# Value blocks of the last attention computed in the second feed-forward, a subtraction on VectorE, and softmax weights turned by matmuls with diagonals

## The edit

Three parts. (1) Value blocks 0 to 7 of the last attention are projected earlier: five in the second feed-forward, one before and two after the query projection of the second attention; their weights are loaded earlier, and the query weights later. The fp32r halves for blocks 2 to 10 are gone, and all blocks are projected in fp32. The load of the last feed-forward's down weights waits for the fourth product of the last attention too. (2) In the second feed-forward VectorE subtracts the second largest logit, ahead of each tile's mix. (3) In the first attention GpSimd writes diagonals of the reciprocals, and an fp32 matmul of the unscaled weights with a diagonal turns and scales at once.

```diff
 l0_attention, gpsimd:
                     eng.wait_ge(rec, i + 1)
+                    after(eng, tr_a, i - 1)
                     for r in range(4):
-                        to = prob[:, i % PLACES, r, :]
-                        last = nc.gpsimd.tensor_scalar(to, to, rinv[:, i, r:r + 1], 1.0, ALU.mult, ALU.mult)
+                        last = nc.gpsimd.tensor_scalar(diag[:, i % 2, r, :], ident[:], rinv[:, i, r:r + 1], 1.0, ALU.mult, ALU.mult)
 l0_attention, tensor:
-                                m = nc.tensor.transpose(ps[:, TR + n, nb * D + mb * P:nb * D + (mb + 1) * P],
-                                                        prob[:, i % PLACES, n * KB + mb, nb * P:(nb + 1) * P], ident[:])
+                                m = nc.tensor.matmul(ps[:, TR + n, nb * D + mb * P:nb * D + (mb + 1) * P],
+                                                     prob[:, i % PLACES, n * KB + mb, nb * P:(nb + 1) * P],
+                                                     diag[:, i % 2, n * KB + mb, :], start=True, stop=True)
 l1_ffn, vector:
+                def less_second(t):
+                    for half in range(2):
+                        l = lg[:, t, half * HALF:(half + 1) * HALF, :]
+                        nc.vector.tensor_tensor(l, l, m2[:, t, :].unsqueeze(1).broadcast_to([P, HALF, O]), ALU.subtract).then_inc(dm, 1)
                 two_largest(0)
                 two_largest(1)
+                less_second(0)
                 mix(0)
+                less_second(1)
                 mix(1)
 l1_ffn, gpsimd:
-                for t in range(T):
-                    eng.wait_ge(tm, 2 * t + 1)
-                    for half in range(2):
-                        l = lg[:, t, half * HALF:(half + 1) * HALF, :]
-                        nc.gpsimd.tensor_tensor(l, l, m2[:, t, :].unsqueeze(1).broadcast_to([P, HALF, O]), ALU.subtract).then_inc(dm, 1)
 l1_ffn, tensor:
                 for n in range(CTILES // VFILL):
                     values_turn(n)
+                for b in range(EARLY3_IN_L1):
+                    values3_early_tensor(b)
 l2_attention, tensor:
+                for b in range(EARLY3_IN_L1, EARLY3 - 2):
+                    values3_early_tensor(b)
                 ln_tensor(eng, 4)
                 xnT_ready(eng, 4)
-                eng.wait_ge(vt_cp, CTILES // VFILL)
                 project(QU, xnT, a2_wq)
+                for b in range(EARLY3 - 2, EARLY3):
+                    values3_early_tensor(b)
 l2_ffn, gpsimd:
-                weights3_rest(gs.eng)
-                context3_rest(gs.eng, FIRST3)
                 for b in range(KEYS3_BETWEEN):
                     keys3_gpsimd(gs, b)
-                    context3_rest(gs.eng, b + SLOTS3)
 l2_ffn, scalar:
-                weights3_round(eng)
-                context3_round(eng, FIRST3)
                 for b in range(KEYS3_BETWEEN):
                     keys3_scalar(ss, b)
-                    context3_round(eng, b + SLOTS3)
 l3:
+        EARLY3 = 8
-        a3_in = load(4, sem("a3_weights"), (a3_wk, d["a3_wk"]), (a3_wv, d["a3_wv"]), (a3_wq, d["a3_wq"]))
-        a3_out_in = load(5, sem("a3_out_weights"), (a3_wo, d["a3_wo"]), order=0)
+        a3_in = load(3, sem("a3_weights"), (a3_wk, d["a3_wk"]), (a3_wv, d["a3_wv"]))
+        a3_out_in = load(5, sem("a3_out_weights"), (a3_wo, d["a3_wo"]), (a3_wq, d["a3_wq"]), order=0)
-        def project3(to, b, w, w_high, w_low):
-
-            if FIRST3 <= b <= LAST3:
-                nc.tensor.wait_ge(rests3, RESTS3 + parts3_step(b))
+        def project3(to, b, w):
             for kb in range(KB):
-                if FIRST3 <= b <= LAST3:
-                    m = three(to, (x3_h[b % SLOTS3][:, kb, :], ctxT_r[:, kb, columns3(b)]), (w_high[:, kb, :], w_low[kb]), kb == 0, kb == KB - 1)
-                else:
-                    m = nc.tensor.matmul(to, ctxT[:, kb, columns3(b)], w[:, kb, :], start=kb == 0, stop=kb == KB - 1)
+                m = nc.tensor.matmul(to, ctxT[:, kb, columns3(b)], w[:, kb, :], start=kb == 0, stop=kb == KB - 1)
             return m
+        EARLY3_BANKS = (5, 6, 5, 6, 5, 6, 0, 1)
+
+        def values3_early_tensor(b):
+
+            if b == 0:
+                nc.tensor.wait_ge(*a3_in)
+                nc.tensor.wait_ge(vt_cp, CTILES // VFILL)
+            after(nc.tensor, v3_cp, b - 1)
+            project3(ps[:, EARLY3_BANKS[b], :], b, a3_wv).then_inc(v3m, 1)
 keys3_tensor:
-            if b < CTILES - LATE:
+            if EARLY3 <= b < CTILES - LATE:
                 values3_tensor(b, V3B)
 sync, before the loads of layers_done 6.5:
                     sp.wait_ge(v3_cp, CTILES)
+                    sp.wait_ge(A3_PRODUCTS, EARLY3 // 2)
```

More of the change, by code:

```diff
@@ L88, in build @@
         xnT = sb("xnT", [P, KB, TOK])
-        with nc.sbuf_tensor("ctxT", [P, KB, CT], F32) as ctxT:
-            pass
-        ctxT_r = sb("ctxT_r", [P, KB, CT], F32R)
+        ctxT = sb("ctxT", [P, KB, CT])
         ident = sb("ident", [P, P])
@@ L224, in l0_attention @@
             prob, probT = wide([PLACES, 4, D]), wide([TURNED_PLACES, 2, KB, D])
+            diag = wide([2, 4, P])
             table_in = take([4])
@@ L385, in build @@
         EXPERT_ROUNDED, EXPERT_PARTS, VECTOR_PARTS = sem("experts_rounded"), sem("experts_rests"), sem("vector_parts")
-        SPLIT3_PARTS = 11
         def experts(name, k, weights, down, take_in, take, small_after, NB, E, act_scale, biased, done, blocks_done, between,
@@ L725, in l3_ffn @@
             return experts("m3", 7, (wab, first), (w2, second), take, carve(C, SPLIT_WORDS, C_WORDS), 6.5, NB, 9, 1.0, False, 1, 16, None,
-                           carve(C_r, 0, SPLIT_WORDS), (17 + SPLIT3_PARTS, 16 + SPLIT3_PARTS, 3), True)
+                           carve(C_r, 0, SPLIT_WORDS), (17, 16, 3), True)
         def l1_attention():
@@ L949, in l1_attention @@
             return tensor, scalar, vector, gpsimd
+        EARLY3_IN_L1 = 5
         def l1_ffn():
@@ L1060, in gpsimd @@
                 ln_gpsimd(gs, 3)
-                eng.wait_ge(*b_in)
-                for t in range(T):
-                    eng.wait_ge(tm, 2 * t + 1)
-                    for half in range(2):
-                        l = lg[:, t, half * HALF:(half + 1) * HALF, :]
-                        nc.gpsimd.tensor_tensor(l, l, m2[:, t, :].unsqueeze(1).broadcast_to([P, HALF, O]), ALU.subtract).then_inc(dm, 1)
             def scalar(ss):
@@ L1077, in scalar @@
                     nc.scalar.activation(p2[:, t, :], gap[:, t, :], ACT.Sigmoid, scale=-1.0).then_inc(pm, 1)
+                for b in range(EARLY3_IN_L1):
+                    values3_early_scalar(ss, b)
                 for t in range(T):
@@ L1508, in scalar @@
                 eng = ss.eng
+                for b in range(EARLY3_IN_L1, EARLY3 - 2):
+                    values3_early_scalar(ss, b)
                 ln_scalar(eng, 4)
+                values3_early_scalar(ss, EARLY3 - 2)
                 eng.wait_ge(kint, QU + 1)
@@ L1515, in scalar @@
                 last.then_inc(qp, 1)
+                values3_early_scalar(ss, EARLY3 - 1)
                 eng.wait_ge(zeroed, 3)
@@ L1833, in l2_ffn @@
             return tensor, scalar, vector, gpsimd
-        A3_QUERIES = sem("a3_queries")
+        A3_QUERIES, A3_PRODUCTS = sem("a3_queries"), sem("a3_products")
         H3, G3 = 16, 4
@@ L1840, in build, with a3_val @@
         W3 = carve(B, 0, B_WORDS)
-        a3_wk, a3_wv, a3_wq, a3_wo = W3([KB, G3 * P]), W3([KB, G3 * P]), W3([KB, H3 * P]), W3([H3, D])
-        a3_in = load(4, sem("a3_weights"), (a3_wk, d["a3_wk"]), (a3_wv, d["a3_wv"]), (a3_wq, d["a3_wq"]))
-        a3_out_in = load(5, sem("a3_out_weights"), (a3_wo, d["a3_wo"]), order=0)
+        EARLY3 = 8
+        a3_wk, a3_wv, early_val, a3_wo = W3([KB, G3 * P]), W3([KB, G3 * P]), W3([EARLY3, G3 * P]), W3([H3, D])
+        a3_in = load(3, sem("a3_weights"), (a3_wk, d["a3_wk"]), (a3_wv, d["a3_wv"]))
         assert W3.at[0] - H3 * D == A3_LATE_AT
         K3 = carve(C, 0, C_WORDS)
-        a3_kT, a3_val = K3([G3, CT]), K3([CTILES, G3 * P])
+        a3_kT, a3_wq, late_val = K3([G3, CT]), K3([KB, H3 * P]), K3([CTILES - EARLY3, G3 * P])
+        a3_out_in = load(5, sem("a3_out_weights"), (a3_wo, d["a3_wo"]), (a3_wq, d["a3_wq"]), order=0)
+        def a3_val(b):
+            return early_val[:, b, :] if b < EARLY3 else late_val[:, b - EARLY3, :]
         a3_qT = K3([BATCH, H3, ROWS])
@@ L1854, in build @@
         w3_ok = VECTOR_PARTS
[L1857 to L1873, removed]
         def columns3(b):
             return slice(b * P, (b + 1) * P)
[L1878 to L1889, removed]
-            for kb in range(KB):
-                last = nc.gpsimd.tensor_tensor(wv_l[kb], a3_wv[:, kb, :], wv_h[:, kb, :], ALU.subtract)
-            last.then_inc(rests3, 1)
-        def context3_round(eng, b):
-            if FIRST3 <= b <= LAST3:
-                after(eng, v3m, b - SLOTS3 + 1 if b - SLOTS3 >= FIRST3 else 0)
```

(36 more changed lines are left out.)

## What the kernel has to compute

```python
# layer 0 attention, on chunks of 16 rows:
ret = einsum('bmn,bcn->bcm', softmax(einsum('bdm,bdn->bmn', qh, kh) * scale), vh)
# layer 1 feed-forward: 8 experts, for every token and every output its two largest router logits
logits = (h @ router_w.T + router_b).reshape(T, O, E)
w, sel = top_k(softmax(logits), 2); w = w / sum(w)
final = einsum('te,teo->to', c, einsum('th,eoh->teo', h, expert_w) + expert_b)
# layer 2: attention with 16 heads of 16, and a feed-forward with ternary weights
gate = silu(bit_linear(x, gate_w, gate_b)); val = bit_linear(x, val_w, val_b)
out = bit_linear(gate * val, out_w, out_b)
# layer 3 attention: 16 query heads, 4 key heads of 128
k = rms_norm(context @ Wk, k_norm_w); v = context @ Wv
```

## Where the time went without the edit

| | us |
|---|---|
| median of 3 runs | 572.21 (569.32 to 574.33) |
| the profiled execution | 573.97 |
| its span, slowest core | 572.2 (cores 562.4 to 572.2) |
| busy PE / PEld / DVE / ACT / POOL | 450.6 / 308.3 / 365.3 / 278.6 / 258.1 |
| first attention, units in the loop (17 to 43 us): PE busy | 25.0 of 26.0 |
| second feed-forward, 186 to 206 us: PE / DVE busy, PE clock | 7.9 / 19.8 of 20.0, 0.67 |
| start of the second attention, 216 to 240 us: PE / DVE busy, PE clock | 10.2 / 10.2 of 24.0, 0.66 |
| third feed-forward, 364 to 376 us: PE / POOL busy | 10.4 / 11.3 of 12.0 |
| same, 376 to 400 us: PE / DVE / POOL busy | 20.4 / 22.1 / 18.7 of 24.0 |
| same, 400 to 426 us: PE busy | 23.4 of 26.0 |

### Its profile

The page is one execution under the profiler, slowest core; times in us unless marked ns, Lnnn a source line. Parts: engine busy times, 40 slices in busy tenths (PEclk is TensorE's granted clock), DMA queues, the critical chain, the costliest instruction groups (busy, mean ns, idle before and its releaser), DMA issues.

```text
span 572.2 us, 8893 instructions; the slowest of 8 cores (562.4 to 572.2 us)
## 1 busy us (share of the span) xinstructions
PE 450.6 (79%) x3241; PEld 308.3 (54%) x3241; DVE 365.3 (64%) x749; ACT 278.6 (49%) x574; POOL 258.1 (45%) x304
## 2 busy tenths in 40 slices
PE   1997999988578284577888748697989899957996
PEld 0553788855433132123433434465649589847895
DVE  3345677765889984588998935869423254036776
ACT  1675364534300320699898846466652455123451
POOL 3555265322203500188787734878662200033782
PEclk9999899988789757577665766899999957986998
DMA  7990000049100006899999983000250130000000
GB/s 218 302 301 10 0 1 1 2 141 302 73 1 1 0 0 207 320 161 178 189 165 175 183 134 147 0 1 1 78 235 2 27 139 1 1 0 1 1 2 19
DMA packets 74707, 53.19 MB, mean 93 GB/s; under 512 B 69829, under 2 KB 70901, under 8 KB 72616
## 3 DMA queue, kind: packets, MB, share of 16 engines
q1 hardware_dynamic: 74664, 52.63, 37.5%
HBM read 35.58 MB, written 0.26 MB: 63 GB/s over the span
## 4 chain that ended last, share of the span: by engine, by line
PE 48%; DVE 22%; POOL 9%; issue 8%; DMA 8%; ACT 4%; SPq 1%; POOLq 0%; DVEq 0%
PE ps L382 11%; DMA arena_c<-arena_b 4%; PE ps L2170 3%; POOL arena_b L1432 3%; DMA arena_b<-arena_b 3%; PE ps L1243 3%; PE ps L2132 2%; PE ps L2178 2%; PE ps L671 2%; PE ps L1312 2%; PE ps L331 2%; PE ps L2150 2%; DVE xn L169 2%; PE ps L1112 2%; PE ps L1104 1%
## 5 line engine op out<-in xcount | busy, mean ns | idle before, releaser
L1481 DVE TENSOR_SCALAR_CACHE_REDUCE arena_a<-ps,arena_c 128x1024 bf16<-128x1024 f32 x64 | 84.1, 1314 | 11.2 <-PE ps L1567 5.2
L1530 ACT ACTIVATE arena_a<-ps,arena_c 128x1024 f32<-128x1024 f32 x64 | 76.7, 1198 | 1.2 <-DVE arena_a L1481 1.2
L382 PE MATMUL ps<-arena_c_r 128*128 128x256 f32 (+1 forms) x378 | 70.4, 330 | 0.9 <-DVE arena_c_r L563 0.9
L1567 PE MATMUL ps<-arena_c 128*128 128x512 bf16 x128 | 55.2, 538 | 14.1 <-ACT arena_a L1530 12.0
L382 PEld LDWEIGHTS ps<-arena_c_r 128*128 128x128 f32 x378 | 55.5, 208 | 6.0 <-DVE arena_c_r L563 1.1
L150 POOL TENSOR_SCALAR var_e<-bn_mv 128x2 f32<-128x2 f32 x8 | 1.5, 191 | 112.4 <-DVE bn_mv L162 112.4
L1432 POOL TENSOR_SCALAR arena_b<-arena_a,arena_c 128x1024 f16<-128x1024 f32 x32 | 35.8, 1119 | 3.3 <-POOL arena_c L1427 0.4
L1432 POOL TENSOR_SCALAR arena_b<-arena_a 128x1024 f16<-128x1024 f32 x32 | 33.4, 1044 | 2.5
L1581 PEld LDWEIGHTS ps<-arena_c 128*128 128x128 f16 x512 | 28.9, 102 | 3.8 <-issue 3.2
L1581 PE MATMUL ps<-arena_c 128*128 128x16 f16 x512 | 30.6, 172 | 0.0
L461 POOL TENSOR_TENSOR arena_b_r<-arena_a,arena_b_r 128x512 fp32r<-128x512 f32 x16 | 21.2, 1327 | 20.4 <-ACT arena_b_r L451 19.6
(11 more groups left out here) (324 smaller groups left out, 1113.0 us busy)
## 6 DMA issues: line engine op xcount, KB each, us to landing
arena_a<-in_m_wa SPq DMA_DIRECT2D x1, 2176.0 KB, 9.1
arena_a<-in_m_wb SPq DMA_DIRECT2D x1, 2176.0 KB, 13.9
arena_b<-in_m_w SPq DMA_DIRECT2D x1, 2176.0 KB, 8.1
ctxT<-in_ctxT SPq DMA_DIRECT2D x1, 2048.0 KB, 12.4
arena_a<-in_m_wa SPq DMA_DIRECT2D x1, 2048.0 KB, 18.1
arena_a<-in_m_wb SPq DMA_DIRECT2D x1, 2048.0 KB, 23.8
arena_a<-in_m_w SPq DMA_DIRECT2D x1, 2048.0 KB, 28.7
arena_a<-in_ctx SPq DMA_DIRECT2D x1, 2048.0 KB, 10.4
```

Of the source, the lines that this page charges most:

```text
L382: m = nc.tensor.matmul(to, a, b, start=start and n == 0, stop=stop and n == 2, **kw)
L1481: nc.vector.tensor_scalar(scaled, score(i, half), nsq[:, j, h:h + 1], start, ALU.mult, ALU.min, accum_out=bias[:, i % 2, half:half + 1]).t ...
L1530: nc.scalar.activation(part(n, half, ex), score(n, half), ACT.Exp, scale=sq[:, j, h:h + 1], bias=bias[:, n % 2, half:half + 1], accum_out= ...
L1567: m = nc.tensor.matmul(score(n, half)[:, b * BANK:(b + 1) * BANK], a2_qT[:, h, j * P:(j + 1) * P], a2_kT[:, h // 2, (2 * half + b) * BANK: ...
```

## Measured

Faster: a run takes 0.8% less time than it did.

| | before | after |
|---|---|---|
| median, us | 571.83 (567.33 to 582.28, 20 executions) | 566.39 (563.56 to 570.65, 20 executions) |
| ratio | | 0.992, interval 0.990 to 0.994 |
| profiled execution / its span, us | 573.97 / 572.2 | 565.6 / 563.7 (cores 560.2 to 563.7) |

The median is 5.4 us lower; by the ratio the kernel is 0.8% faster, about 4.5 us; 14 us were forecast.

What follows compares the result with a forecast made beforehand. TensorE was taken to bound the first attention, VectorE the middle of the second feed-forward, a four-engine loop the keys beside the third. Sum: 572.2 + 5 - 5 - 2 - 12 = 558 us, range 550 to 566.

Steps and rivals of the forecast that it cites:

- The failed step: Third feed-forward: with GpSimd's rests gone, VectorE's own work of about 42 us sets the pace; about 12 us won.
- The last attention was counted as fixed: Last attention: forecast change of 0 us; it has no term in the sum.
- First attention, 5 us slower: First attention: eight matmul turns cost TensorE 6.5 us more, less about 1 us for GpSimd scaling 128 columns instead of 256.
- Second feed-forward, 5 us faster: Second feed-forward: 2.4 us from VectorE subtracting, last products 5.2 instead of 7.95 us with TensorE kept warm; together 5 us won.
- Start of the attention of layer 2, 2 us faster: Called second attention there: LayerNorm's transposes and query projection ran at half clock; 2 us more won at its start.
- The strongest way to the other side: First attention's turns bound by weight loads, costing 18 us; second feed-forward's value blocks win nothing, third stage only 8; about 582 us.

## Review

### Why the prediction missed

**The change gave 5.4 of the 14 us forecast, because the third feed-forward gave 0.7 of 12 us.** Eight value blocks (the projections of the last attention's values) used to run there between the steps. Moving them out left TensorE idle in waits of 2.7 to 3.6 us for GpSimd's part in each key block; the granted clock of the stage's first part fell to 0.78, and the matmuls that the stage depends on ran at the lower level of 1.2 GHz (eight gate records 3.44 us instead of 1.89). With all value blocks put back between the steps, the stage took 55.2 us instead of 58.7. With the blocks still early and discarded projections in their old places it took 55.2 us as well, on the four of eight cores that held the full clock; the other four ran at about 0.81 and took 57.0 to 63.7. So dropping the split of the projections into fp32r halves (GpSimd's rests, ScalarE's rounding) won 4.2 us, and the clock took 3.5 of them back. The 3.5 are an upper value: cores with the same code in this stage spread from 56.9 to 59.0 us, and by the lowest median of three such kernels it is 2.4. The Trainium skill, page "TensorE: Matmul & The Clock Gate", section "HAM oscillation — how this bites in real kernels", says of a kernel whose bursts of matmuls are parted by waits for DMA that a long enough wait sets the clock back, and the next burst starts at the reduced one. The trace agrees in the main, for waits for GpSimd: 0.78 in the first part, and 1.00 where discarded matmuls keep TensorE at work, though a wait of 3.19 us is left there.

**The failed step: "VectorE's own work (about 42 us) then sets the pace: about 12 us won".** It took one engine's busy time over the whole stage for the stage's pace, and it gave TensorE's clock no place. VectorE's work was forecast well, it has 40.1 us there after the change (14.8 + 21.6 + 3.7), but the stage takes 58.7, since it has three parts with three limits:
- The first part (26.4 us before, 24.4 after) follows a loop through all engines, with VectorE busy for 15 us. Here the end of the splitting helps: 21.6 us as long as TensorE stays at 2.4 GHz.
- The middle (23.4 before, 23.0 after) is VectorE's program in its order, busy for 21.6 us. Next to nothing that the change removes lies in it. With two of VectorE's 2.06 us steps left out it fell to 20.2 us; with TensorE busy for 5.4 us more of it, it stayed 23.0.
- The last part (9.7 before) is TensorE's own, busy throughout, and unsplit projections make it dearer: 10.65 us when TensorE enters it on time. It was 11.5 in the changed kernel, since the clock had fallen once more in the middle, behind a wait of 2.33 us (eight records 1.91 us instead of 1.04), and TensorE was about 0.9 us late.

With TensorE kept at work the stage took 55.2, 55.2 and 55.0 us (all blocks in the loop; discarded projections, on four cores; five late blocks moved to the first steps). Even so the gain would have been 4.2 to 4.4 us, and no arrangement that was run comes near the 47.4 (59.4 less 12) of the forecast.

**The last attention was counted as fixed.** At the median it is (91.4 and 91.1 us), so it is no part of the miss, but it decides which core is the slowest. It takes 89.6 us in cores that stay at the full clock and 94 to 100 us in cores whose clock is 0.50 for 14 to 20 us of it. Windows of 15 us in the kernel after, core 2:

```profile
452.60:467.60 15.00, 14.46 (x93) 13.04 (x90) 8.29 (x19) 7.05 (x27) 0.00 (x0) 0.54 0.00 1
```

and core 5, the same work:

```profile
455.60:470.60 15.00, 14.23 (x144) 12.37 (x143) 9.34 (x22) 8.96 (x35) 0.00 (x0) 1.00 0.00 1
```

The core at 0.54 gets 93 records done where the other gets 144. In the profiled execution of the kernel before two of eight cores took 97.2 us, after the change one took 95.8. When value blocks 8 to 12 were moved to the first steps of the third feed-forward, that stage took 55.0 us and the median core was 2.5 us faster than after the change, yet the kernel took 566.6 us, as after the change: the last attention had cores of 96.8 to 98.7 us. What decides which core loses its clock there stays open.

**What held, in part by luck.**
- *First attention, 5 us slower: it was 4.7, with two errors that cancel.* A turn went from 1.09 to 2.05 us, a record 0.128 us where 0.11 was taken; the first turn went from 1.97 to 3.78. Over eight turns that is 8.5 us more for TensorE where 6.5 was said, so about 4 us were set off where 1 was said. GpSimd's scaling, to which this 1 us was put down, fell from 1.84 to 1.42 us a unit; on the slowest cores TensorE's waits late in the stage fell from 3.6 to 1.3 us, and the projection behind the first turn took 2.10 us instead of 3.46. With the transposes put back alone the stage took 46.7 us and the next stage did not change.
- *Second feed-forward, 5 us faster: it was 5.4, again by errors that cancel.* The subtraction alone is worth 3.9 us (61.5 to 57.6), where 2.4 was said (its own terms, 7 less 4.9, give 2.1); the value blocks alone are worth 1.0 (61.5 to 60.5), where 2.75 was said (7.95 less 5.2). VectorE's four subtractions cost 4.7 us, about as forecast, so what was taken too small is the time that VectorE lost beside GpSimd. The value blocks are worth 1.5 once the subtraction is VectorE's: 57.6 to 56.1. With the subtraction put back on GpSimd the kernel took 575.2 us, and two of VectorE's 128x256 operations again took 2.57 and 2.55 us instead of 0.42, beside GpSimd's 5.07. The Trainium skill, page "GPSIMD Engine Reference", section "1. Specifications", says that GpSimd's SBUF interfaces are shared with VectorE, with contention for VectorE's instructions in a 2-port mode or with two SBUF inputs; the trace agrees, with those 2.55 us for operations of two inputs.
- *Start of the attention of layer 2, 2 us faster: the stage's median fell by 1.2, and the matmuls at its start account for 0.7.* TensorE waits 3.5 us for the LayerNorm. The transposes behind the wait fell from 1.12 to 0.66 us, but the query projection behind them only from 3.78 to 3.58, at a clock that had fallen again. The value blocks kept the clock up only to that wait, and where the rest of the 1.2 us comes from stays open.
- *The strongest way to the other side* (turns bound by weight loads at 3.31 us, 582 us in all) did not come: a turn at the full clock took 2.05 us.

### What to carry to other kernels

Before work is moved away from a TensorE that waits for others, see what its waits do to its clock without it: here eight projections of 1.73 us taken out of a stage made it 2.4 to 3.5 us longer. The busy time of one engine over a whole stage is a lower bound and no forecast; split the stage where the limit changes, and credit a saving only in the part whose limit it lowers. With eight cores the slowest one counts, so a gain that every core has at the median can be lost in a later stage in which some cores drop their clock.

### What the runs showed of the hardware that was not expected

- Matmuls whose output nobody reads shortened a stage from 58.7 to 55.2 us, on the four of eight cores that held the full clock.
- A wait's length alone does not tell whether the clock falls. Behind waits of 2.70 and 2.33 us, with TensorE idle for much of the time before, matmuls soon ran at the half clock (gate product 3.44 us instead of 1.89). Behind a wait of 3.19 us they ran at the full clock, where discarded projections had kept TensorE busy ahead of it for 7 us nearly without a break.
- There is a third value of the granted clock, about 0.81, also with TensorE busy all the time. It does not need the discarded projections: every kernel here shows it in some cores, the one before too. In the changed kernel cores 4 and 5 had it in the second feed-forward, while cores 6 and 7 of the same die, at the same work, did not. Cores 4 and 6:

```profile
178.00:190.00 12.00, 12.00 (x37) 5.26 (x35) 11.79 (x27) 1.16 (x3) 0.00 (x0) 0.81 0.00 1
...
178.00:190.00 12.00, 10.93 (x39) 4.88 (x37) 11.76 (x28) 1.76 (x4) 0.00 (x0) 1.00 0.01 2
```

What sets it stays open. With the discarded projections four cores had it for 25 us or more of the third feed-forward, and the other four, which had 55.2 us there, had it in the second and took 62.0 to 62.3 us for that one instead of 55 to 57.
